# Layer 0's feed-forward: the gate product and the output units in one stage, with the second up projection's first units issued ahead of the scales

## The diff under test

The stages q4b and q4c become one block, `phase_q4_product_output`. The work of q4c is the same, put behind q4b's on each engine without a barrier between; its two pairs of int16 tiles are q4b's `gq` and `sq` used again. TensorE starts the second projection's unit 0 as soon as the first pass's maximum has been taken from that PSUM buffer (`u_read`), and can go up to four units into the second pass before ScalarE has converted any. The 20 identity matmuls are dropped. VectorE waits for its last products and maxima, then makes the scales as before. SyncE still waits for all stores of the product before it issues the first loads of the second part.

```diff
--- before.py
+++ after.py
@@ -1215,7 +1215,101 @@
                         v.tensor_reduce(cols(k.gtop, t, 1), g, AX.X, ALU.max).then_inc(g_max, 1)


-def phase_q4_product(k, wu):
+class OutputUnits:
+
+
+    def __init__(self, k, ph, wu, ring, whole, ps_u, u_read):
+
+        nc = k.nc
+        NT = k.NB * S // TB
+        BANKS, RING = len(ps_u), len(ring)
+        LAST = NT * HQ4
+        STREAM = LAST // 2
+        xT = [x_space(k, c).bitcast(F16) for c in range(NT)]
+        pq, uq = whole[0:2], whole[2:4]
+        part, every = (ph.sb(f"out_{n}", [P, 2]) for n in ("part", "every"))
+        part_ready, every_ready, step = (ph.sem(f"out_{n}") for n in ("part_ready", "every_ready", "scale_step"))
+        u_done, uq_ready, pq_ready, o_ready, o_max = (
+            ph.sem(f"out_{n}") for n in ("up_done", "uq_ready", "pq_ready", "o_ready", "o_max"))
+        p_loaded, o_stored = ([ph.sem(f"out_{n}{i}") for i in range(RING)] for n in ("p_loaded", "o_stored"))
+        STEPS = 9
+
+        def sync(sp):
+            def load(at):
+                wait(sp, o_stored[at % RING], 16 * (at // RING))
+                if at >= RING:
+                    sp.wait_ge(o_max, stream_unit(at - RING) + 1)
+                sp.dma_start(ring[at % RING][:, :], k.unitD[at]).then_inc(p_loaded[at % RING], 16)
+
+            def store(t):
+                at = stream_index(t)
+                sp.wait_ge(o_ready, t + 1)
+                sp.dma_start(k.unitD[at], ring[at % RING][:, :]).then_inc(o_stored[at % RING], 16)
+
+            for at in range(RING - 1):
+                load(at)
+            for t in range(LAST):
+                if streamed(t // HQ4):
+                    if stream_index(t) + RING - 1 < STREAM:
+                        load(stream_index(t) + RING - 1)
+                    store(t)
+            for i in range(RING):
+                sp.wait_ge(o_stored[i], 16 * ((STREAM - 1 - i) // RING + 1))
+
+        def tensor(pe):
+            for t in range(LAST):
+                c, u = divmod(t, HQ4)
+                wait(pe, uq_ready, t + 1 - BANKS)
+                if t < BANKS:
+                    pe.wait_ge(u_read, LAST + t + 1 - BANKS)
+                project_unit(nc, ps_u[t % BANKS], wu, xT[c], u).then_inc(u_done, 1)
+
+        def gpsimd(pool):
+            pool.wait_ge(part_ready, 2)
+            nc.gpsimd.partition_all_reduce(every[:, :], part[:, :], P, bass.bass_isa.ReduceOp.max).then_inc(every_ready, 1)
+
+        def scalar(act):
+            act.wait_ge(step, STEPS)
+            for t in range(LAST):
+                if streamed(t // HQ4):
+                    at = stream_index(t)
+                    act.wait_ge(p_loaded[at % RING], 16 * (at // RING + 1))
+                wait(act, o_ready, t - 1)
+                nc.scalar.activation(pq[t % 2], unit_home(k, ring, t), ACT.Identity, scale=k.col("prod_mult")).then_inc(pq_ready, 1)
+                act.wait_ge(u_done, t + 1)
+                nc.scalar.activation(uq[t % 2], ps_u[t % BANKS][:, :], ACT.Identity, scale=k.col("up_mult")).then_inc(uq_ready, 1)
+
+        def vector(dve):
+            v = nc.vector
+
+            def product(t):
+                dve.wait_ge(pq_ready, t + 1)
+                dve.wait_ge(uq_ready, t + 1)
+                v.tensor_tensor(unit_home(k, ring, t), pq[t % 2], uq[t % 2], ALU.mult).then_inc(o_ready, 1)
+
+            def product_max(t):
+                dve.wait_ge(o_ready, t + 1)
+                v.tensor_reduce(cols(k.omax, t, 1), unit_home(k, ring, t), AX.X, ALU.max, apply_absolute_value=True).then_inc(o_max, 1)
+
+            v.tensor_reduce(part[:, 0:1], k.pmax[:, 0:LAST + 1], AX.X, ALU.max).then_inc(part_ready, 1)
+            v.tensor_reduce(part[:, 1:2], k.umax[:, 0:LAST], AX.X, ALU.max).then_inc(part_ready, 1)
+            dve.wait_ge(every_ready, 1)
+            done = finish_scale(dve, v, step, 0, every[:, 0:1],
+                                (None, None, 32767.0, 1e-12, k.col("prod_unit"), k.col("prod_scale"), k.col("prod_mult")))
+            done = finish_scale(dve, v, step, done, every[:, 1:2],
+                                (None, None, 32767.0, 1e-12, k.col("sum_unit"), k.col("up_scale"), k.col("up_mult")))
+            v.tensor_scalar(k.col("o_unit"), k.col("prod_scale"), k.col("up_scale"), None, ALU.mult).then_inc(step, 1)
+            assert done + 1 == STEPS
+            product(0)
+            for t in range(LAST):
+                if t + 1 < LAST:
+                    product(t + 1)
+                product_max(t)
+
+        self.sync, self.tensor, self.gpsimd, self.scalar, self.vector = sync, tensor, gpsimd, scalar, vector
...
+def phase_q4_product_output(k, wu):
...
@@ -1240,6 +1334,7 @@
             ph.sem(n) for n in ("up_done", "up_read", "gq_ready", "sig_ready", "sq_ready", "prod_ready"))
         g_loaded, prod_stored = ([ph.sem(f"{n}{i}") for i in range(RING)] for n in ("g_loaded", "prod_stored"))
         STEPS = 5
+        output = OutputUnits(k, ph, wu, ring, [gq[i][:, :] for i in range(2)] + [sq[i][:, :].bitcast(I16) for i in range(2)], ps_u, u_read)

         with nc.Block() as block:

@@ -1263,6 +1358,7 @@
                         store(t)
                 for i in range(RING):
                     sp.wait_ge(prod_stored[i], 16 * ((STREAM - 1 - i) // RING + 1))
+                output.sync(sp)

             @block.tensor
             def _(pe):
@@ -1270,14 +1366,13 @@
                     c, u = divmod(t, HQ4)
                     wait(pe, u_read, t + 1 - BANKS)
                     project_unit(nc, ps_u[t % BANKS], wu, xT[c], u).then_inc(u_done, 1)
-                pe.wait_ge(u_read, LAST)
-                pe.wait_ge(prod_ready, LAST - 1)
-                keep_busy(k, ps_u[0][:, 0:512], 20)
+                output.tensor(pe)

             @block.gpsimd
             def _(pool):
                 pool.wait_ge(part_ready, 1)
                 nc.gpsimd.partition_all_reduce(every[:, :], part[:, :], P, bass.bass_isa.ReduceOp.max).then_inc(every_ready, 1)
+                output.gpsimd(pool)

             @block.scalar
             def _(act):
@@ -1300,6 +1395,7 @@
                         integers(t + 1)
                 act.wait_ge(top_step, 2)
                 nc.scalar.activation(top_sig[:, :], top_gq[:, :], ACT.Sigmoid, scale=k.col("gate_scale")).then_inc(top_sig_ready, 1)
+                output.scalar(act)

             @block.vector
             def _(dve):
@@ -1341,108 +1437,10 @@
                 v.tensor_scalar(top_sq[:, :], top_sig[:, :], 65536.0, None, ALU.mult).then_inc(top_step, 1)
                 dve.wait_ge(top_step, 3)
                 v.tensor_tensor(cols(k.pmax, LAST, 1), top_gq[:, :], top_sq[:, :], ALU.mult).then_inc(top_step, 1)
-
-
-def phase_q4_output(k, wu):
...
+                dve.wait_ge(prod_ready, LAST)
+                dve.wait_ge(u_read, LAST)
+                dve.wait_ge(top_step, 4)
+                output.vector(dve)
...
@@ -3773,8 +3771,7 @@
                 phase_ln_scale(k, "ln0f", xmax, True, (32767.0, 1e-12, False, k.col("x_scale"), k.col("x_mult")),
                                [(k.col("sum_unit"), k.col("x_scale"), 1.0 / W_SCALE)])
                 phase_q4_gate(k, wT[0])
-            phase_q4_product(k, wuT)
-            phase_q4_output(k, wuT)
+            phase_q4_product_output(k, wuT)
         phase_q4_down(k, wdT, 4)
```

## The program it belongs to

```
def _L0_ffn_ref(x, w_gate, w_up, w_down):
    def act_qdq(x):
        qmax = 2.0 ** (ACT_BITS - 1) - 1.0
        scale = jnp.maximum(jnp.max(jnp.abs(x)) / qmax, 1e-12)
        return jnp.clip(jnp.round(x / scale), -qmax - 1.0, qmax) * scale
    ...
    x = act_qdq(x)
    up = act_qdq(x @ lpbq_dequant(w_up).T)
    gate = act_qdq(x @ lpbq_dequant(w_gate).T)
    sig = fixed_qdq_u16(jax.nn.sigmoid(gate))
    gate = act_qdq(gate * sig)
    o = act_qdq(gate * up)
    return o @ lpbq_dequant(w_down).T
```

## Baseline

| | |
|---|---|
| time, median of 3 runs | 1685.84 us (1685.20 to 1686.43) |
| the profiled execution's own time | 1686.18 us |
| its span, slowest core (core 7) | 1684.5 us |
| spans of the 8 cores | 1675.9 to 1684.5 us |
| TensorE busy (matmul) | 1419.1 us, 84% |
| VectorE busy | 1266.9 us, 75% |
| ScalarE busy | 930.0 us, 55% |
| GpSimd busy | 471.7 us, 28% |

### Its profile

The page is one execution under the profiler, slowest core; times in us unless marked ns, Lnnn a source line. Parts: engine busy times, 40 slices in busy tenths (PEclk is TensorE's granted clock), DMA queues, the critical chain, the costliest instruction groups (busy, mean ns, idle before and its releaser), DMA issues. The chain is left out here.

```text
span 1684.5 us, 26733 instructions; the slowest of 8 cores (1675.9 to 1684.5 us)
## 1 busy us (share of the span) xinstructions
PE 1419.1 (84%) x9602; PEld 936.0 (56%) x9602; DVE 1266.9 (75%) x2305; ACT 930.0 (55%) x1491; POOL 471.7 (28%) x548
## 2 busy tenths in 40 slices
PE   7888897999999799959977569996986799766698
PEld 5677675455443244448865357874434587534455
DVE  4888887799799979957768548887897865584643
ACT  4566674777478768886824534442863343266231
POOL 4766762000000000013340137776373001004100
PEclk8899999999999899979989889998997898999799
DMA  6442221333355456678858576662700000000000
GB/s 190 132 132 64 64 76 38 151 151 125 125 163 177 163 186 200 175 256 278 301 183 263 172 185 190 192 190 72 237 1 26 14 14 2 0 1 25 1 1 26
DMA packets 107011, 208.15 MB, mean 124 GB/s; under 512 B 14208, under 2 KB 51968, under 8 KB 105856
## 3 DMA queue, kind: packets, MB, share of 16 engines
q1 hardware_dynamic: 106880, 206.45, 38.5%
HBM read 132.94 MB, written 73.40 MB: 122 GB/s over the span
## 5 line engine op out<-in xcount | busy, mean ns | idle before, releaser
L1061 PE MATMUL q4b_ps_u<-X,wuT_high 128*128 128x512 f16 x384 | 115.7, 383 | 6.2 <-PEq L72 2.5
L1061 PE MATMUL q4c_ps_u<-X,wuT_high 128*128 128x512 f16 x384 | 114.7, 380 | 0.8 <-PEq L72 0.8
L1061 PE MATMUL q4a_ps_g<-X,wgT_high 128*128 128x512 f16 x384 | 114.6, 380 | 0.0
L1611 PE MATMUL q4d_ps_d<-wdT_high,uq 128*128 128x256 f16 x384 | 66.8, 279 | 16.1 <-DVE uq L1556 16.1
L2062 ACT ACTIVATE mlstm_E<-mlstm_ps_a 128x512 f32<-128x512 f32 x96 | 57.2, 596 | 39.3 <-PE mlstm_ps_a L2000 26.4
L276 PE MATMUL att_ps_o<-uq 128*128 128x256 f16 x384 | 52.8, 292 | 27.9 <-issue 27.9
L2129 DVE TENSOR_TENSOR mlstm_C<-mlstm_ps_qk,mlstm_E 128x512 f32<-128x512 f32 x96 | 65.3, 681 | 12.2 <-PE mlstm_ps_qk L2021 9.5
L1061 PE MATMUL q4b_ps_u<-X,wuT_low 128*128 128x512 f16 x192 | 73.5, 383 | 0.0
L1061 PE MATMUL q4c_ps_u<-X,wuT_low 128*128 128x512 f16 x192 | 73.1, 381 | 0.0
L1061 PE MATMUL q4a_ps_g<-X,wgT_low 128*128 128x512 f16 x192 | 72.8, 379 | 0.0
L1528 POOL TENSOR_TENSOR q4d_vp<-q4d_ctx,q4d_vmean 128x256 f32<-128x256 f32 x64 | 45.1, 726 | 89.5 <-DMA values<-q4d_vp 68.9
(11 more groups left out here) (693 smaller groups left out, 4469.6 us busy)
## 6 DMA issues: line engine op xcount, KB each, us to landing
units<-q4a_gate SPq DMA_DIRECT2D x24, 512.0 KB, 2.7
q4b_gate<-units SPq DMA_DIRECT2D x24, 512.0 KB, 4.1
units<-q4b_gate SPq DMA_DIRECT2D x24, 512.0 KB, 4.9
q4c_prod<-units SPq DMA_DIRECT2D x24, 512.0 KB, 4.2
units<-q4c_prod SPq DMA_DIRECT2D x24, 512.0 KB, 4.9
q4d_o<-units SPq DMA_DIRECT2D x24, 512.0 KB, 7.4
values<-q4d_vp SPq DMA_DIRECT2D x32, 260.0 KB, 4.6
mlstm_va<-values SPq DMA_DIRECT2D x32, 260.0 KB, 3.7
```

The lines of the kernel that those rows point to most:

```text
L1061: mm = nc.tensor.matmul(out[:, b * TB:(b + 1) * TB], weights[:, h * H0 + j * P:h * H0 + (j + 1) * P], xp[:, (part * DH + h) * TB:(part * D ...
L1611: mm = nc.tensor.matmul(ps_d[c % BANKS][:, j * D:(j + 1) * D], part_of(c * HQ4 + h // 2, o)[:, h % 2 * TB + j * P:h % 2 * TB + (j + 1) * P ...
```

## A guess before measuring

TensorE was taken to set the second pass's pace: ending some 10 us earlier through four units done ahead, less 2 us for a half-clock restart, summed to minus 8.2 us, so 1677.6 us, range 1674.8 to 1680.8.

## On the chip

Change in run time: -0.26%.

| | before | merged |
|---|---|---|
| median of 19 runs | 1688.64 us | 1683.32 us |
| ratio to before (95% interval) | 1 | 0.9974 (0.9964 to 0.9984) |
| profiled execution's own time | 1686.18 us | 1679.31 us |
| its span, slowest core | 1684.5 us | 1677.6 us |
| spans of the 8 cores | 1675.9 to 1684.5 us | 1662.5 to 1677.6 us |

The change makes the kernel faster by 0.26%, which is 4.4 us of 1688.64 (2.7 to 6.1 us by the interval). The forecast was 8.2 us. The median of before over these 19 runs lies 2.8 us above that of the three runs known at first. Five of the 19 runs of the kernel before and four of the 19 of the merged one took 2 to 8% longer, in the merged kernel with a lower granted clock on one die; the medians take these runs in and the ratio does not, so the ratio compares the two kernels and not the 5.3 us between the medians.

The account below looks back on a forecast made before the run.

Parts of the forecast that it names:

- The gain at TensorE: Merged stage's second pass: four units done before ScalarE frees a buffer, so TensorE ends at 712.8 instead of about 723.
- a restart at half clock: Second pass, after TensorE has stood idle for 8 us: slow first matmuls, charged 2 us against the gain.
- the loads and the tail behind TensorE stay as they were: End of the stage: loads start near 597.8 either way, following the product's stores; the tail behind TensorE is unchanged.
- The price of VectorE: Second pass: VectorE busy 36.38 of 40.00 us; its 48 units at 2.4 us end near 715, inside the tail.
- The absolute time: Whole kernel after the change: 1677.6 us, counted from 1685.84 us.

## Review

### Why the prediction was wrong in size

**Outcome and main cause.** Merging the two stages and letting TensorE run four units ahead made the kernel 0.26% faster (0.9974, 0.9964 to 0.9984), 4.4 us, where 8.2 us were forecast. The main cause of the shortfall is SyncE's order of streamed loads and stores: the load of each streamed unit was issued only when the store just ahead of it had landed, and the next store only behind that load. 19 such steps stand in a row (in core 6, from the store at 602.37 to the last load at 708.96 us, 5.61 us each on the mean), and they ended the stage in place of TensorE. VectorE's last maximum came 4.9 us behind TensorE's last matmul before (mean of the cores) and 7.8 us after the change, up to 9.3 us. With only store and load exchanged, so that a load waits for the store before last, that lag was 4.73 to 4.74 us in all cores and the time 0.9948 of before (0.9919 to 0.9976), 8.8 us (4.0 to 13.7), about what had been forecast for the change. Directly beside the merged kernel, on the same chip, that exchange took off 3.7 us (1.2 to 6.2), the size of the shortfall of 3.8 us.

**The gain at TensorE: right in mechanism and in size.** The prediction had TensorE's second pass end some 10 us earlier, less 2 us for a restart at half clock. Measured, first to last matmul of both passes went from 279.9 to 270.2 us (mean of 8 cores), 9.7 us, of which some 8 us are the change's, as the next paragraph shows. The head start is what gave it: with TensorE held back until the scales were known, and the barrier and the identity matmuls still gone, first to last matmul took 279.4 us and the time was 0.9993 of before (0.9969 to 1.0016). The restart cost 1.6 us in core 6 (8 matmuls in 3.35 us instead of 1.7), close to the 2 us charged; in cores 1 and 2 thirteen matmuls ran at half clock, some 1 us more. The Trainium skill, "TensorE: Matmul & The Clock Gate", section "Wait — 56ns, not 53.3ns?", gives 426.7 ns from start to start for 512 columns at 1.2 GHz; the trace is close to it, with 3.35 us for 8 matmuls, 419 ns each, at the restart.

**What the prediction did not see at TensorE.** In the trace before, some cores ran part of the second pass below full clock, others did not, and in the trace after none did. Core 0 before, busy time and granted clock (PEclk) of a stretch in the second pass:

```profile
602.00:608.00 6.00, 6.00 (x26) 2.53 (x24) 4.91 (x5) 4.47 (x6) 0.00 (x0) 0.84 0.47 170
608.00:620.00 12.00, 12.00 (x49) 5.04 (x48) 9.41 (x8) 8.19 (x8) 0.00 (x0) 0.84 0.48 111
```

and core 0 after:

```profile
602.00:608.00 6.00, 6.00 (x30) 2.70 (x29) 6.00 (x7) 5.89 (x7) 0.00 (x0) 1.00 0.26 97
608.00:620.00 12.00, 12.00 (x57) 5.48 (x56) 12.00 (x11) 11.44 (x11) 0.00 (x0) 1.00 0.62 179
```

At a granted clock of 0.84 over 18 us, between its two levels, TensorE loses 0.16 x 18 = 2.9 us. Cores 0 to 3 of the kernel before show this in the trace, cores 6 and 7 a quarter of it, cores 4 and 5 nothing; 4 x 2.9 + 2 x 0.7 over 8 cores is an estimate of 1.6 us, about what lies between the 8.2 us forecast and the 9.7 us found at TensorE. It belongs to that one execution and not to the change: a trace of the kernel before in which only the loads were issued three streamed units ahead of the store instead of four, with a time that cannot be told from before (0.9993), has no such stretch in any core. Its core 0:

```profile
608.00:620.00 12.00, 12.00 (x57) 5.49 (x56) 10.85 (x10) 9.80 (x11) 0.00 (x0) 1.00 0.75 220
```

There TensorE's two passes took 278.2 us on the mean, and the merged kernel's 270.2 us are 8.0 us less than that, where 8.2 us were forecast. What makes the lower clock appear was not tried.

**The step that failed: that the loads and the tail behind TensorE stay as they were.** The prediction asked when the first loads start, took that time to be the same either way, and let the rest follow TensorE. The first loads went out at nearly the same time, 1.9 us sooner behind the stage's start on the mean, but two other things were wrong. The loads do not run ahead freely, they hang on the stores: a streamed unit needs a whole round of store, landing, load and next store, 5.6 us on the mean, three rounds for every six units, so 16.7 us, while TensorE needs 15.4 us for six units at full clock (72 matmuls at 40/187 us). Before, the same chain ran at the same pace. Core 0 of the kernel before, its first store and last load of the output stage (19 steps, 5.64 us each), TensorE's last matmul and VectorE's last maxima:

```profile
606.13 0.32 SPq L1383 DMA_DIRECT2D units<-q4c_prod  x1
...
713.37 0.32 SPq L1378 DMA_DIRECT2D q4c_prod<-units  x1
...
719.81 0.38 PE L1061 MATMUL q4c_ps_u<-X,wuT_low 128*128 128x512 f16 x1
...
722.59 2.34 DVE L1430 TENSOR_REDUCE omax<-q4c_prod 128x1 f32<-128x1024 f32 x2
```

There the last load goes out 6.8 us ahead of TensorE's end (7.2 us on the mean of the cores), in the merged kernel 2.5 us ahead of it on the mean. From the last load to the last maximum at least 9.9 us pass in every core, and 4.7 us from TensorE's end, so the chain shows as soon as the last load goes out less than some 5.2 us ahead of TensorE's end. By this estimate it was hidden by 2 us before, less than the 10 us that the change took from TensorE's path: in one core of eight it was seen already, with the last load 3.7 us ahead and a lag of 6.4 us instead of 4.7. And the chain starts with the first streamed product, which came only about 5 us sooner (from 167.8 to 162.8 us behind the stage's start in core 0), as it hangs on ScalarE's start and not on TensorE's. A path that moves by 5 us beside one that moves by 10 us becomes the later one. With the loads issued three streamed units ahead instead of four in the kernel before, the time was 0.9993 of before (0.9977 to 1.0009): only the merged kernel needs it. The Trainium skill, "DMA: Bandwidth & Descriptors", section "Anatomy of one DMA — SWDGE (gpsimd) path", says of a DMA issued by GpSimd that its semaphore update cannot fire until the last byte is confirmed landed in the target memory, and that HBM is the heaviest target. Here SyncE issues the DMAs, and the trace agrees in kind: the next load goes out 5.4 us behind the store's issue (703.58 to 708.96), not right behind it; how much of that is the confirmation no run here shows.

**The price of VectorE** was right: 36.46 of 40 us busy in the middle of the pass, still under TensorE. Only while it caught up with TensorE's head start was it busy throughout (12.00 of 12 us from 608 to 620 us in core 0).

**The absolute time.** It was counted from 1685.84 us, the median of three runs; over 19 runs the kernel before has a median of 1688.64 us, 2.8 us more. That moved the measured time towards the top of the range of 1674.8 to 1680.8 us, but it does not explain the miss: the range stands for a gain of 5.0 to 11.0 us, and the 4.4 us by the ratio lie below it too. The missing 3.8 us of gain (8.2 less 4.4) agree with the 3.7 us that the exchange of store and load gave back.

**What stays open.** In the two traces the stage gained 6.6 us on the mean (286.5 to 279.9) and the time 4.4 us (2.7 to 6.1). Most of the difference is the lower clock in the trace of before: from the trace of the kernel before with loads three units ahead, in which every core kept full clock, the stage went from 284.6 to 279.9 us, 4.7 us. That is one trace of each kernel; how often the kernel before has such a stretch in its timed runs is not known. And with the loads of the merged kernel issued three units ahead instead of four, the stage was as short as with store and load exchanged (276.7 and 277.2 us), yet pairs of cores at a mean granted clock of 0.91 to 0.92 appeared in 10 of 12 runs and made the time 1.0044 of before; with store and load exchanged they appeared in none of 10. The two were timed on different chips, and the first was run only once on the chip of the second, undisturbed. No trace of such a pair was caught, so that cause is open.

### What to carry to other kernels

When a change moves the engine that sets the pace of a stage, look for every chain that ends in the same stage and ask by how much each one moves: here TensorE moved by 10 us and a chain of stores and loads by 5 us, and the stage got the smaller of the two. In a ring of buffers on one queue, a load that reuses the buffer of the store just ahead of it turns the whole stream into a series of round trips; count them (19 x 5.6 us here) and compare with the pace of the compute, and if they are close, issue the store first or let the load wait for an older store (here the first of the two gave the better time, the second had the slower pairs of cores). A wait that shows in one core of eight before the change is a sign of the next limit.

### What was not expected of the hardware

- In four of the eight cores of the kernel before, the granted clock of TensorE was 0.84 over 602 to 620 us while it was busy throughout, and 1.00 in the same stretch of core 4. The clock record of core 0 has one piece of 15.1 us there at 0.8125 of full speed, which is neither of the two levels (1.2 and 2.4 GHz). The Trainium skill, "TensorE: Matmul & The Clock Gate", section "Seeing it yourself", names a third state of the clock at 13/16, which a peak-current limit puts on a whole die and holds while the load lasts. The level is the same as here, 0.8125, and cores 0 to 3 of one die have it together; but of the other die cores 6 and 7 have it for 3.9 us and cores 4 and 5 not at all, it ended after 15.1 us with TensorE still busy, and no other trace of this case has it, though TensorE is busy in all eight cores there too. Where they differ the measurement decides; whether it is that limit, no run here shows.
- With one program, pairs of neighbouring cores (0 and 1, 2 and 3, 4 and 5, 6 and 7) had spans near 1697 us at a clock of 0.91 to 0.92 in 10 of 12 runs, while the other cores had 1672 us at 0.93; a program with nearly the same stage times had none in 10, on another chip.
- From issue to the next load behind its landing, a store of 512 KB to HBM took 5.1 to 5.6 us in this stream (core 6, from the second store on), while loads ran beside it.
